# A graph network, linear attention and a mixture of experts in one kernel: sums of squares on another engine, x stored transposed, wider matmuls, and weight maxima taken later

## What was changed

- `kv_squares` does 16 squares of 64 columns for a tile, each with its sum written to the column of `msc` (accum_out), in place of one of 1024; the reductions of L1350 go.
- In the sort SP stores every transposed tile of x from `xT` to a new array in memory; in the steps it loads the pair back into `xT` (at XT_AT, four groups after the product of the pair that had the buffer). `out_transposes` and `mixed_xT` go, and the product stands at the group of OUT_AT itself; the later steps of a pair move five groups ahead.
- In the second dense layer the two matmuls of a column block become one of 512 columns; high and low sum land in two halves of the bank, and VectorE adds both (one more operation in `z_tile`). The column of ones in that table isn't needed, and its memset goes.
- The maxima of the experts' weights move from the steps to the first dense layer: nine loads of 1 MB (the last, of biases, small) in six buffers inside the second table's memory, three issued at groups 514, 516 and 518, six by SP between the slabs of pair 0 and those of pair 1; six reductions ahead of VectorE's first z, three behind the second; the scales by small matmuls in pair 1. `weight_scales` keeps the maxima of the layers' weights.
- Two waits ahead of a merge change places.

```diff
-SPILL_AT = {n + 14: p for n, p in OUT_AT.items()}
-XIN_AT = {n + 18: p + 2 for n, p in OUT_AT.items() if p + 2 < NP}
+SPILL_AT = {n + 9: p for n, p in OUT_AT.items()}
+XIN_AT = {n + 13: p + 2 for n, p in OUT_AT.items() if p + 2 < NP}
+XT_AT = {n + 4: p + 2 for n, p in OUT_AT.items() if p + 2 < NP}
-WLOAD_AT = {HEAVY_AT + 26: 0, **{WMAX_AT + 10 * k + 2: k + 1 for k in range(4)}}
+WLOAD_AT = {PB[-2] // 4 + 2 + 2 * n: n for n in range(3)}
...
@@ SP
+            for t in range(NT):
+                sp.wait_ge(s_mxT, t + 1)
+                sp.dma_start(xt_out[t * P:(t + 1) * P, :], xT[t % 2][:, 0:D]).then_inc(s_xts[t % 2], 16)
...
             def weights_in(n):
-                if n == 0:
-                    sp.wait_ge(s_heavy, 1)
+                if n >= 6:
+                    sp.wait_ge(s_wred, n - 4)
...
+                if n in XT_AT:
+                    sp.wait_ge(s_op, 2 * XT_AT[n] - 2)
+                    xT_pair(XT_AT[n])
...
             for p in range(3):
                 load_slabs(0, p)
+                if p == 0:
+                    for n in range(2):
+                        sp.wait_ge(s_spill[n], sum(k % 2 == n for k in range(NP)) * 16)
+                    for n in range(3, 9):
+                        weights_in(n)
...
@@ ScalarE
                 if t >= 2:
                     act.wait_ge(s_kvp, t - 1)
+                    act.wait_ge(s_xts[t % 2], t // 2 * 16)
...
-                act.activation(kv_sq[t % 4], kv[t % 4], ACT.Square).then_inc(s_kvq, 1)
+                w = window_of(t)
+                k = windows_before(w) % 2 * 120 + (t - WSTART[w]) * 16
+                for g in range(2 * HEADS):
+                    ins = act.activation(kv_sq[t % 4][:, g * DH:(g + 1) * DH], kv[t % 4][:, g * DH:(g + 1) * DH], ACT.Square,
+                                         accum_out=msc[:, k + g:k + g + 1])
+                ins.then_inc(s_kvq, 1)
...
@@ TensorE
-            def out_transposes(p):
-                if p == 0:
-                    pe.wait_ge(s_sc, 3)
-                    pe.wait_ge(s_w, 16 * 11)
-                else:
-                    pe.wait_ge(s_oxT, p)
-                transposes(xn[:, p * 2 * D:(p + 1) * 2 * D], bank[4]).then_inc(s_otp, 1)
...
-                if n in OUT_AT:
-                    out_transposes(OUT_AT[n])
                 for q_out in range(2):
-                    if n - 6 - q_out in OUT_AT:
-                        out_product(OUT_AT[n - 6 - q_out], q_out)
+                    if n - q_out in OUT_AT:
+                        out_product(OUT_AT[n - q_out], q_out)
...
-                    mm(o[:, 0:D + 1], a, xtab[l][:, cb, D:2 * D + 1], start=cb == 0, stop=False)
-                    m = mm(o[:, 0:D], a, xtab[l][:, cb, 0:D], start=False, stop=cb == NT - 1)
+                    if l == 0:
+                        mm(o[:, 0:D + 1], a, xtab[l][:, cb, D:2 * D + 1], start=cb == 0, stop=False)
+                        m = mm(o[:, 0:D], a, xtab[l][:, cb, 0:D], start=False, stop=cb == NT - 1)
+                    else:
+                        m = mm(o, a, xtab[l][:, cb, 0:2 * D], start=cb == 0, stop=cb == NT - 1)
...
@@ VectorE
-                for t in range(WSTART[w], WSTART[w + 1]):
-                    dve.wait_ge(s_kvq, t + 1)
-                    k = b + (t - WSTART[w]) * 16
-                    ins = dve.tensor_reduce(msc[:, k:k + 16], kv_sq[t % 4].rearrange("p (g e) -> p g e", e=DH), axis=AX.X, op=ALU.add)
-                link(ins)
+                dve.wait_ge(s_kvq, WSTART[w + 1])
...
-            def mixed_xT(p):
-                dve.wait_ge(s_otp, p + 1)
-                dve.tensor_copy(xT[p % 2][:, :], bank[4]).then_inc(s_oxT, 1)
...
-            dve.memset(xtab[1][:, :, 2 * D:XW], 1.0)
+            for n in range(6):
+                weights_max(n)
...
+                if l == 1:
+                    link(dve.scalar_tensor_tensor(z, agg[:, D:2 * D], u, rows, op0=ALU.mult, op1=ALU.add))
+                    rows = z
+                dve.scalar_tensor_tensor(z, agg[:, 0:D], u, rows, op0=ALU.mult, op1=ALU.add).then_inc(s_z[l], 1)
...
                 z_tile(l, 0, 0, 1)
+                if l == 0:
+                    for n in range(6, 9):
+                        weights_max(n)
+                    expert_maxima()
                 layer(1, 1)
+                if l == 0:
+                    expert_scales()
```

More of the change, by code:

```diff
@@ L277, in gps_layer @@
         zeros = tabs[:, 11776:12288]
-        fw_all = tabs[:, 2048:6144]
+        fw_part = [outer[:, n * 2048:(n + 1) * 2048] for n in range(6)]
+        fw_max = small[:, 286:294]
         g_s = big[:, 0:512]
@@ L399, in gps_layer @@
         s_pick, s_fw1, s_fw2, s_fvec = sem("experts_chosen"), sem("w1_in"), sem("w2_in"), sem("out_vectors_in")
-        s_wmax, s_wred, s_rowmax, s_scrow, s_scall = (sem("all_weights_in"), sem("weights_reduced"), sem("maxima_in_rows"),
+        s_wmax, s_wred, s_rowmax, s_scrow, s_scall = ([sem(f"weights{n}_in") for n in range(6)], sem("weights_reduced"), sem("maxima_in_rows"),
                                                       sem("scales_in_row"), sem("scales_everywhere"))
@@ L459, in _ @@
             x_pair(1)
+            sp.wait_ge(s_kvp, NT)
+            for n in range(2):
+                sp.wait_ge(s_xts[n], NT // 2 * 16)
+            xT_pair(0)
+            xT_pair(1)
             sp.dma_start(gab, ga.to_broadcast([P, D])).then_inc(s_fvec, 16)
@@ L1131, in pair @@
                 z_transposes(l, p - 1, 1 - b)
+                first = l == 0 and isinstance(p, int)
+                if first:
+                    expert_maxima()
                 dense(l, p, b, 1, 0)
+                if first:
+                    expert_scales()
                 product(l, p - 1, 1 - b)
@@ L1560, in weights_max, with scale_rows, row_maxima, expert_maxima @@
             def weights_max(n):
-                dve.wait_ge(s_wmax, 16 * (n + 1))
-                dve.tensor_reduce(small[:, 304 + n:305 + n], fw_all, axis=AX.X, op=ALU.max, apply_absolute_value=True).then_inc(s_wred, 1)
+                dve.wait_ge(s_wmax[n % 6], 16 * (n // 6 + 1))
+                if n < 8:
+                    part, to = fw_part[n % 6], fw_max[:, n:n + 1]
+                else:
+                    part, to = fw_part[n % 6][:, 0:NE * F // P], small[:, 46:47]
+                dve.tensor_reduce(to, part, axis=AX.X, op=ALU.max, apply_absolute_value=True).then_inc(s_wred, 1)
+            def scale_rows(mx, to, back):
+                link(dve.tensor_scalar(mx, mx, 2.0 ** -30, 2.0 ** 60, op0=ALU.max, op1=ALU.min))
+                mxi = mx.bitcast(I32)
+                link(dve.tensor_scalar(mxi, mxi, 0x7F800000, None, op0=ALU.bitwise_and))
+                link(dve.tensor_scalar(to.bitcast(I32), mxi, -1.0, float(268 << 23), op0=ALU.mult, op1=ALU.add))
+                dve.tensor_scalar(back.bitcast(I32), mxi, -float(14 << 23), None, op0=ALU.add).then_inc(s_scrow, 1)
+            def row_maxima(mx, count):
+                link(dve.tensor_reduce(mx, bank[7][0:1, 0:count * P].rearrange("o (n p) -> o n p", p=P), axis=AX.X, op=ALU.max))
+            def expert_maxima():
+                dve.wait_ge(s_wred, 10)
+                dve.tensor_reduce(small[:, 44:46], fw_max.rearrange("p (n h) -> p n h", h=4), axis=AX.X, op=ALU.max).then_inc(s_wred, 1)
+                dve.wait_ge(s_rowmax, 2)
+                mx = small[0:1, 308:311]
+                row_maxima(mx, 3)
+                link(dve.scalar_tensor_tensor(mx[:, 2:3], mx[:, 0:1], 256.0, mx[:, 2:3], op0=ALU.mult, op1=ALU.add))
+                scale_rows(mx, fsc[0:1, 0:3], fsc[0:1, 5:8])
+            def expert_scales():
+                dve.wait_ge(s_scall, 2)
+                dve.tensor_copy(fsc[:, 0:3], bank[7][:, 384:387])
+                link(dve.tensor_copy(fsc[:, 5:8], bank[7][:, 387:390]))
+                dve.tensor_scalar(fsc[:, 10:11], fsc[:, 5:6], 1.0 / X_SCALE, None, op0=ALU.mult)
+                link(dve.tensor_tensor(fsc[:, 11:12], fsc[:, 6:7], fsc[:, 7:8], op=ALU.mult))
             def weight_scales():
```

92 lines of the change are left out of this document (45 added, 47 removed).

## The program it belongs to

```python
xn = layernorm(x)                                   # x: 6250 x 256
x = x + gnn(xn, [src, dst]) + mix(xn)               # 200000 edges
x = x + ffn(layernorm(x))

def gnn(x, edges):                                  # two layers of
    agg = segment_sum(x[col], row); deg = max(count, 1)
    h = (x + agg / deg) @ W.T + b
    return silu(layernorm(h) * g + beta)

def mix(x):                                         # 8 heads of 64
    q, k, v = split(x @ w_qkv.T)
    k, v = instance_norm(k), instance_norm(v)       # over each head's 64
    return (q @ (k.T @ v) / N) @ w_out.T + b_out

def ffn(x):                                         # 8 experts, the best 2
    p = softmax(mean(x) @ Wr + br); ...             # one choice for all rows
    return layernorm(sum_of_two(w_e * (gelu(x @ W1[e] + b1[e]) @ W2[e] + b2[e])) + x)
```

## Baseline

| | us |
|---|---|
| median of 3 runs | 3197.08 (3196.41 to 3199.31) |
| the profiled run: device time | 3197.08 |
| the profiled run: span of its instructions | 3195.3 |
| TensorE busy in the span | 2600.2 (81%) |
| VectorE busy | 1978.8 (62%) |
| ScalarE busy | 1305.8 (41%) |

### Profiler output for the unedited kernel

One profiled execution on the slowest core, in us unless ns is written; L12 is line 12 of the kernel. 1 busy time (PEld: TensorE's weight loads), 2 busy tenths in 40 slices (PEclk: granted clock), 3 DMA queues, 4 the chain that ended last, 5 costly groups with the idle time before them and its releaser, 6 DMA issues. The chain is left out here.

```text
span 3195.3 us, 54444 instructions
## 1 busy us (share of the span) xinstructions
PE 2600.2 (81%) x16782; PEld 1837.9 (58%) x16782; DVE 1978.8 (62%) x4818; ACT 1305.8 (41%) x2207; POOL 170.0 (5%) x160
## 2 busy tenths in 40 slices
PE   0776556757778888877679999999899999976997
PEld 0343333323345454443258888888688888864665
DVE  8999999899899999899812222222122222246555
ACT  0443223256657666666922222222122222235666
POOL 0000000000000000000000000000011111114000
PEclk9888778788989999999879999999899999988999
DMA  5000000025123233233244444444644444411000
GB/s 165 0 1 0 0 0 1 22 74 182 70 92 130 90 131 114 91 117 123 105 134 147 144 144 155 144 143 130 202 141 135 133 136 141 133 31 37 20 26 28
DMA packets 153846, 304.75 MB, mean 95 GB/s; under 512 B 28963, under 2 KB 125476, under 8 KB 153700
## 3 DMA queue, kind: packets, MB, share of 16 engines
q1 hardware_dynamic: 101796, 217.44, 21.3%
q10 hardware_dynamic: 51776, 85.24, 7.4%
q0 software_dynamic: 128, 0.26, 0.0%
HBM read 196.54 MB, written 106.37 MB: 95 GB/s over the span
## 5 line engine op out<-in xcount | busy, mean ns | idle before, releaser
L1093 PE MATMUL banks<-outer,ring 128*128 128x257 f16 x2450 | 543.7, 274 | 15.7 <-DMA outer<-table,heavy 8.7
L1093 PE MATMUL banks<-tabs,ring 128*128 128x257 f16 x2450 | 542.2, 274 | 8.4 <-DMA ring<-counts 8.4
L1094 PE MATMUL banks<-outer,ring 128*128 128x256 f16 x2450 | 543.5, 273 | 0.0
L1094 PE MATMUL banks<-tabs,ring 128*128 128x256 f16 x2450 | 542.1, 273 | 0.0
L749 ACT ACTIVATE ring<-banks 128x512 f16<-128x512 f32 x637 | 382.5, 600 | 375.7 <-POOLq L610 374.2
L1062 PE MATMUL banks<-ring 128*128 128x512 f16 x1102 | 340.5, 422 | 135.3 <-SPq L509 60.3
L750 ACT ACTIVATE banks<-banks 128x512 f32<-128x512 f32 x637 | 384.1, 603 | 0.0
L1687 DVE TENSOR_SCALAR ring<-val,outer 128x512 f16<-128x512 f16 x1102 | 316.0, 345 | 20.6 <-PE banks L1062 20.5
L1062 PEld LDWEIGHTS banks<-ring 128*128 128x128 f16 x1102 | 152.8, 146 | 294.1 <-issue 252.7
L1093 PEld LDWEIGHTS banks<-outer,ring 128*128 128x128 f16 x2450 | 238.6, 97 | 49.0 <-DMA outer<-table,heavy 8.9
L1062 PE MATMUL banks<-outer,ring 128*128 128x512 f16 x549 | 196.6, 426 | 84.1 <-DVE big L1687 51.3
(11 more groups left out here) (341 smaller groups left out, 3482.1 us busy)
## 6 DMA issues: line engine op xcount, KB each, us to landing
ring<-counts SPq DMA_DIRECT2D x98, 800.0 KB, 4.7
counts<-ring ACTq DMA_DIRECT2D x84, 896.0 KB, 4.0
ring<-counts SPq DMA_DIRECT2D x98, 768.0 KB, 4.0
tabs<-in_fw SPq DMA_DIRECT2D x4, 2048.0 KB, 9.8
outer<-in_x SPq DMA_DIRECT2D x5, 1280.0 KB, 13.5
outer<-in_x SPq DMA_DIRECT2D x25, 256.0 KB, 2.7
residual<-outer SPq DMA_DIRECT2D x25, 256.0 KB, 2.1
table<-tabs SPq DMA_DIRECT2D x25, 256.0 KB, 2.5
```

Source lines behind the costliest of these rows:

```text
L1093: mm(o[:, 0:D + 1], a, xtab[l][:, cb, D:2 * D + 1], start=cb == 0, stop=False)
L1094: m = mm(o[:, 0:D], a, xtab[l][:, cb, 0:D], start=False, stop=cb == NT - 1)
```

## A guess before measuring

VectorE was taken to bound sort and steps, TensorE the dense layers. Sort -8, steps -31, dense layer 0 +7 and dense layer 1 -1 took 3197 us to 3164, range 3125 to 3235.

## Timing with the edit

The kernel now needs 1.4% less time.

The changed kernel took 3153.34 us in the median (3148.23 to 3154.47), the kernel before in the same measurement 3198.12: a ratio of 0.9859, 95% interval 0.9847 to 0.9871. That is 44.8 us less, where 33 were forecast.

A forecast was written before the change was run, and what follows sets the result against it.

The forecast's parts named there:

- row windows: Sort, 12 windows: the second set of squares makes ScalarE the bound, period 14.5 us at c = 0.28, 4 us lost.
- rounds: Sort, six odd rounds: merges start sooner, 2.4 us each, 14 back; 2 us lost in even rounds, so -12.
- maxima and scale arithmetic: Steps: four maxima of 4.41 us leave VectorE, 15 us taken as gain, and about 1 us of scale arithmetic.
- copies of xT (with SP +2): Steps: 25 copies of 0.68 us removed, 17 us gained (8 to 25), less 2 us for reloads issued by SP.
- dense layer 0: First dense layer: weight loads delay pair 1's slabs 6 us, small matmuls cost 1; +7, from +1 to +12.
- dense layer 1: Second dense layer: 512-column matmuls gain 2 us, VectorE's extra operation costs 1; -1, from -8 to +1.
- c: Sort, ScalarE: spacing of one 64-column square with its sum, taken as 0.28 us, between 0.16 and 0.47.
- the formula 10.0 + 16c: Sort: row-window period in us when ScalarE's second set of 16 squares ends the window; 14.5 at c = 0.28.
- the floor that I gave for VectorE, 11.8: Sort: shortest row-window period VectorE's own work allows, 14.1 - 2.35 = 11.8 us, however fast the squares.
- The rival at 0.47: Sort: sums cost a full second instruction, the sort loses 76 us, total 3248 us, slower; chance 0.16.
- the 2.6 us that I held back for dense runs of cells: Steps: of 17.6 us of maxima only 15 counted, since ScalarE's copying out of cells could stand in the way.
- my two rates: Dense layer 0, 5 MB of loads: 24.5 us at the old weight loads' rate, stall 9; 17 at the slabs', stall 1.

The follow-up runs named there:

- the reload alone: Kernel before with only x stored transposed in the sort and loaded back in the steps, its transposes and copies gone: 3189.36 us, ratio 0.9972.
- the run with the second tile undone: Changed kernel with the second tile of each of 12 row windows squared whole and summed on VectorE again: 3139.66 us.
- the fastest kernel: Changed kernel with second-tile sums on VectorE, output products three groups apart, and one-hot rings letting VectorE lead by three groups, products' sum one group later: 3097.81 us.
- the experiment: Changed kernel with five unused 1 MB copies more on SyncE's queue ahead of the slabs of dense 0's second pair: 3169.39 us.
- the kernel with both other edits: Changed kernel with the second tile of each row window summed on VectorE and the two output products three groups apart: 3123.50 us.
- the first try: Kernel before with only the two output products of a step three groups apart, the sum of the products not moved: 3196.20 us, ratio 0.9997.

## Review

### Why the prediction was right, and where its terms were off

The direction came as worked out, and so did the largest part, the maxima. The forecast total was 33 us, some 12 short: row windows, rounds and both dense layers came out better by 17 us together, the copies worse by 5. So the errors partly cancelled. Term by term (us), forecast, measured and what the measured number rests on:

| term | forecast | measured | from |
|---|---|---|---|
| row windows | +4 | 0 | period 14.1 before and after |
| rounds | -12 | -14.8 | distances of the transposes |
| maxima and scale arithmetic | -16 | -15.5 | maxima in the steps again, so less the cost in dense layer 0 |
| copies of xT (with SP +2) | -15 | -10 | the reload alone; 5.5 in its groups 140 to 424 |
| dense layer 0 | +7 | +1 | stretch |
| dense layer 1 | -1 | -5 | stretch |

The measured ones add up to 44.3, the medians differ by 44.8; that they meet so closely is luck, since the runs behind them vary by a few us. The stretches of the one profiled run give rounds 14.8, groups 24 to 140 18.7, groups 140 to 424 9.6, dense layer 1 5.2, less 1.1 in dense layer 0: 47.2 of the 48.8 us.

**Squares.** The step that carried the risk held: a row window became bound by ScalarE's last 16 squares. With c = 0.239 the formula 10.0 + 16c gives 13.8 us, and the trace 14.1; the floor that I gave for VectorE, 11.8, plus one reduction of 1.22 is 13.0, which the run with the second tile undone showed. I took c as 0.28 between 0.16 and 0.47. The mis-sized piece is the overlap of the second instruction: I let it add 0.12, as the Sqrt does, and it adds 0.093. The rival at 0.47, slower than before, needed no overlap at all; the two rows of 0.25 and 0.20 us in one spacing of 0.239 exclude it.
The Trainium skill (ScalarE: Activation LUTs, section What ACT_TABLE_LOAD costs) gives, as an estimate, 146 ns from a square of 64 columns to what follows it; the trace agrees, 0.146 us from a square to its read. By it alone the sum came to 3134 us, since that section of the Trainium skill has no price for the read.

**Rounds.** 2.4 to 2.6 us came back in each of six rounds, as forecast, since the transposes were next; the 2 us set aside for late squares were not needed.

**Copies of xT.** This is the term that was mis-sized. The working held 8 us (half swallowed by waits for TensorE) to 25 and took 17; measured were 10 us in the time of the reload alone (5.5 in its groups 140 to 424), and 9.6 by stretches of the changed kernel (6.7 in the mixing stretches, 2.9 between them). The failed step is "what it waits for are TensorE's bursts, which lose four transposes per pair": VectorE's waits did not shrink with the transposes, they grew, from 31.4 to 38.0 and 42.0 us. The bursts that stop VectorE are the two products one after the other, which the change leaves as they were. They were worth 19 to 20 us in either kernel, so they don't explain why the reload brought less than its copies. That a lead of only two groups costs time is shown for the fastest kernel (25.7 us). Whether the reload brings its 17 us with the deeper ring was not tried, so for the 7 us or more themselves the cause is argued.

**Maxima.** Right, and even the 2.6 us that I held back for dense runs of cells came: where VectorE is busy 61.69 of 63 us, work taken off it counts in full. The groups 24 to 140 lost 18.7 us, for 17.6 of maxima and some 1.3 of arithmetic.

**Dense layer 0.** I took a stall of 6 us between 1 and 9; it was 0.72. The loads came at the higher of my two rates. The first slabs were in at 1590.0 and the five loads at 1606.1, so 5 MB took 16 us, where the two rates gave 17 and 24.5; and the 5 MB more of the experiment cost 15.1 us. The step that failed is the choice between the two rates: the 9.8 us of a weight load is the time from issue to landing of a load that has SP's queue to itself. The five that stand behind one another took 10 to 16 us each from issue to landing, but they overlapped and landed 3.0 to 4.2 us apart.

**Dense layer 1.** 0.217 for 0.219 us over the layer's 2450 blocks (the prediction had 2500) is 5 us; I had the range (1 to 8) and took 2. I had left out that the 257th column goes too, which is 1.6 us of it. The Trainium skill (TensorE: Matmul & The Clock Gate, section Back-to-back issue gap) gives 131 ns for a matmul of 512 columns in a stream with weight loads; the trace has 217 at a granted clock of 0.99 to 1.00, the 2.4 GHz level. Its formula for one alone, N/2.4 + 2.5 ns, is by the Trainium skill too long for a stream of this width, and yet at 216 it meets the row.

### What to carry to other kernels

Work moved to a slower engine costs only where it stands last in its stage, so leave the last piece where it was: here one tile of two, worth 13.7 us. When two engines that hand work over through a ring both wait for each other, try the ring's depth before taking work away: the copies gone were worth 5 to 10 us, a third group of lead 25.7 (in the kernel with both other edits; in the kernel before it wasn't tried). Short pieces on TensorE that stand side by side in program order are worth spreading (19 to 20 us), but then look which later instruction is left standing close behind the last piece, or the wait only moves, as it did in the first try.

### What was not expected of the hardware

A square with a sum shows as two instructions of 0.25 and 0.20 us, and a pair follows the next in 0.239 us: the read overlaps both its square and the next one. And one wide matmul of 512 columns, with one weight load in place of two, gained 2 ns on a pair of 257 and 256 (0.217 against 0.219 us): the halved weight loads (PEld 267.34 us busy after, 495.28 before in the earlier trace rows) had been hidden behind matmuls.
